# Residual loads moved to Pool's queue, and unit 1's first copies moved from ScalarE to DVE

### What is the reference?

```python
def _gn(v, G=32, eps=1e-5):
    g = v.reshape(B_, H_, W_, G, C_ // G)
    m = jnp.mean(g, axis=(1, 2, 4), keepdims=True)
    s = jnp.var(g, axis=(1, 2, 4), keepdims=True)
    return ((g - m) / jnp.sqrt(s + eps)).reshape(v.shape)

def _L0_conv_ref(x, h):
    h0 = h[::-1]
    h1 = sign * h                      # sign = -1, +1, -1, ...
    out = x
    for axis in range(1, x.ndim):      # x: (4, 256, 256, 256) f32, NHWC
        s, w = jnp.split(out, 2, axis=axis)
        out = _recon_axis(s, w, h0, h1, axis)   # both upsampled by 2, filtered, added
    return out

x = x + _L0_conv_ref(_gn(x), L0_conv_h)
```

### What does the change do?

Two things change. The residual loads leave SP's queue: the first four are issued by Pool after it has made the coefficient matrices, and each later one behind the store of the unit after its buffer's last. In batch 0 DVE (`put_first`) copies unit 1's channel products to z, with a semaphore of its own (`z_first`), while ScalarE keeps unit 0's; DVE's records of units 8 and 9 move behind all five adds of unit 0. `unit_of` is the inverse of the order in which channel products are made, and the counts on `z_ready` are adapted.

```diff
--- before.py
+++ after.py
@@ -207,6 +207,7 @@
         c_done = sem("c_done")
         stashed = sem("stashed")
         z_ready = sem("z_ready")
+        z_first = sem("z_first")
         hw_done = sem("hw_done")
         added = sem("added")
         shift_shares_ready = sem("shift_shares_ready")
@@ -225,7 +226,13 @@
 
         def z_count(b, k, j):
 
-            return c_count(b, k, j) + b * RANGES
+            if (b, k) == (0, 0):
+                return j + 1
+            return c_count(b, k, j) + (b - 1) * RANGES
+
+        def unit_of(g):
+            b, r = divmod(g, STRIPS * RANGES)
+            return (b, r % 2, r // 2) if r < 2 * RANGES else (b, *divmod(r, RANGES))
 
         def hw_count(b, n, j):
             return (b * STRIPS + n) * RANGES + j + 1
@@ -245,13 +252,6 @@
 
                     sp.wait_ge(extra_used, b)
                 sp.dma_start(x_extra[:, :], extra[b]).then_inc(extra_loaded, 16)
-
-            def load_resid(v):
-                s = v % RS
-                if v >= RS:
-
-                    sp.wait_ge(stored[s], 16 * (v // RS))
-                sp.dma_start(resid[s][:, :], resid_in[v // UNITS, v % UNITS]).then_inc(resid_loaded[s], 16)
 
             for v in range(UNITS):
 
@@ -269,8 +269,6 @@
             sp.dma_start(taps_sb[:, :, :], taps).then_inc(consts_loaded, 16)
             sp.dma_start(masks_sb[:, :], masks).then_inc(consts_loaded, 16)
             sp.dma_start(mean_mat[:, :], ident).then_inc(mean_mat_loaded, 16)
-            for v in range(RS):
-                load_resid(v)
             for v in range(UNITS, RING):
                 load_x(v)
             for v in range(ALL):
@@ -279,8 +277,6 @@
                     load_extra(b + 1)
                 if v + RING < ALL:
                     load_x(v + RING)
-                if v >= 2 and v - 2 + RS < ALL:
-                    load_resid(v - 2 + RS)
 
 
             s = (ALL - 1) % RS
@@ -313,10 +309,17 @@
             third = masks_sb[:, :].rearrange("p (j o) -> p j o", o=1).broadcast_to([P, THIRDS, CO])
             nc.gpsimd.tensor_tensor(m_c[:, :].rearrange("p (j c) -> p j c", c=CO), a_c, third, ALU.mult).then_inc(coef_ready, 1)
 
+            for v in range(RS):
+                pool.dma_start(resid[v][:, :], resid_in[0, v]).then_inc(resid_loaded[v], 16)
             for v in range(ALL - 1):
 
                 pool.wait_ge(added, RANGES * (v + 1))
                 pool.dma_start(out[v // UNITS, v % UNITS], resid[v % RS][:, :]).then_inc(stored[v % RS], 16)
+                if v >= 1 and v - 1 + RS < ALL:
+
+                    s, w = (v - 1) % RS, v - 1 + RS
+                    pool.wait_ge(stored[s], 16 * (w // RS))
+                    pool.dma_start(resid[s][:, :], resid_in[w // UNITS, w % UNITS]).then_inc(resid_loaded[s], 16)
             for s in range(RS):
                 pool.wait_ge(stored[s], 16 * ((ALL - 1 - s + RS - 1) // RS))
 
@@ -352,8 +355,11 @@
                 g = c_count(b, k, j) - 1
                 if g >= BANKS_C:
 
-                    before = g - BANKS_C
-                    pe.wait_ge(z_ready, before + 1 + before // (STRIPS * RANGES) * RANGES)
+                    before = unit_of(g - BANKS_C)
+                    if before[:2] == (0, 1):
+                        pe.wait_ge(z_first, before[2] + 1)
+                    else:
+                        pe.wait_ge(z_ready, z_count(*before))
                 for n in range(PRODUCTS[j]):
                     q = PRODUCT0[j] + n
                     for at in range(0, P, HALF):
@@ -368,7 +374,11 @@
 
             def rows_columns(b, n, j):
 
-                pe.wait_ge(z_ready, z_count(b, n + 1, j))
+                if (b, n) == (0, 0):
+                    pe.wait_ge(z_ready, z_count(0, 0, j))
+                    pe.wait_ge(z_first, j + 1)
+                else:
+                    pe.wait_ge(z_ready, z_count(b, n + 1, j))
                 g = hw_count(b, n, j) - 1
                 if g >= BANKS_HW:
 
@@ -464,7 +474,7 @@
             std(0)
             for b in range(B):
                 for j in range(RANGES):
-                    for k in range(2):
+                    for k in range(1 if b == 0 else 2):
                         put_range(b, k, j)
                     keep_first(b, j)
                 for k in range(2, STRIPS):
@@ -593,6 +603,15 @@
                 dve.wait_ge(mc_done, b + 1)
                 nc.vector.tensor_copy(mc_full[b % 2][:, :], ps_stat[:, 0:N2]).then_inc(mc_ready, 1)
 
+            def put_first(j):
+                dve.wait_ge(c_done, c_count(0, 1, j))
+                src, n = ps_c[(c_count(0, 1, j) - 1) % BANKS_C], WIDTHS[j] * 2
+                to = z[64:128, FIRST[j]:FIRST[j] + WIDTHS[j], :].rearrange("p t (r q c) -> p (t r) q c", r=2, q=2)
+                for q in range(2):
+                    ins = nc.vector.tensor_copy(to[:, :, q, :], src[q * 64:q * 64 + 64, 0:n * CO].rearrange(
+                        "p (n c) -> p n c", c=CO))
+                ins.then_inc(z_first, 1)
+
             def add_range(b, n, j):
                 v = b * UNITS + n
                 if j == 0:
@@ -629,18 +648,22 @@
             variance(0)
             scale_matrix(0)
             matrix_out(0)
+            for j in range(2):
+                put_first(j)
             for b in range(B):
                 following = b + 1 < B
                 for n in range(STRIPS):
                     ahead = n == SUMS_UNIT and following
                     for j in range(RANGES):
                         add_range(b, n, j)
+                        if (b, n) == (0, 0) and j + 2 < RANGES:
+                            put_first(j + 2)
                         if ahead and j == 2:
                             variance(b + 1)
                             scale_matrix(b + 1)
                         if following and n == SUMS_UNIT + 1 and j == 0:
                             matrix_out(b + 1)
-                        if following:
+                        if following and (b, n) != (0, 0):
                             for u in STATS[n]:
 
                                 for piece in (range(2 * j, min(2 * j + 2, RANGES)) if u + 1 == UNITS else (j,)):
@@ -649,6 +672,10 @@
                             sum_moments(b + 1)
                         if following and n == SHIFT_AT and j == 2:
                             pick_shift(b + 1)
+                    if (b, n) == (0, 0):
+                        for j in range(RANGES):
+                            for u in STATS[0]:
+                                unit_stats(UNITS + u, j)
                     if n == 0 and following:
                         extra_stats(b + 1)
                     if n + 2 == SHIFT_AT and following:
```

### Where does the old version spend its time?

How to read it: one execution, slowest core, us unless ns; L and a number is a source line. 1 busy time by engine, 2 the same in 40 slices (tenths; PEclk the granted TensorE clock), 3 DMA queues, 4 the chain that set the end, 5 groups by cost and what they waited for, 6 DMA issues and landing times.

```text
span 430.7 us, 14925 instructions; the slowest of 8 cores (420.0 to 430.7 us)
## 1 busy us (share of the span) xinstructions
PE 362.2 (84%) x6200; PEld 347.2 (81%) x6200; DVE 237.9 (55%) x521; ACT 201.2 (47%) x386; POOL 20.3 (5%) x42
## 2 busy tenths in 40 slices
PE   0001997899999989979999979989998899999996
PEld 0001896899999989979999969979998899999995
DVE  3689506895555519597536419596356423333333
ACT  0010098144446695414447685424447594444471
POOL 0000300000000000000000000000000000000000
PEclk9999999899999999999999999999999999999999
DMA  7999999879999799999999899998996555545425
GB/s 225 323 337 328 332 337 322 344 202 330 355 298 300 288 287 301 319 308 354 332 313 318 308 272 289 319 318 302 331 309 229 197 208 202 214 181 208 176 100 197
DMA packets 17058, 120.71 MB, mean 280 GB/s; under 512 B 2400, under 2 KB 2912, under 8 KB 5344
## 3 DMA queue, kind: packets, MB, share of 16 engines
q1 hardware_dynamic: 12528, 87.25, 64.5%
q0 software_dynamic: 4464, 32.51, 18.9%
HBM read 86.20 MB, written 33.55 MB: 278 GB/s over the span
## 4 chain that ended last, share of the span: by engine, by line
PE 56%; DMA 13%; issue 8%; SPq 7%; ACT 7%; DVE 5%; POOL 1%; ACTq 0%; DVEq 0%; POOLq 0%
PE ps_hw L379 41%; PE ps_c L360 14%; DMA x_ring<-x 10%; ACT z L442 7%; DMA masks_sb<-masks 4%; SPq L261 3%; DVE records L489 3%; SPq L263 2%; DVE resid L609 2%; SPq L269 0%; PE ps_stat L327 0%; PE ps_stat L342 0%; POOL taps_sb L301 0%; SPq L268 0%; DVE sums L524 0%
## 5 line engine op out<-in xcount | busy, mean ns | idle before, releaser
L442 ACT ACTIVATE z<-ps_c 64x384 f32<-64x384 f32 (+1 forms) x320 | 162.1, 507 | 162.6 <-PE ps_c L360 157.6
L379 PE MATMUL ps_hw<-m_hw,z 128*64 128x112 f32 (+1 forms) x3296 | 225.6, 265 | 6.7 <-DVE resid L609 3.7
L379 PEld LDWEIGHTS ps_hw<-m_hw,z 128*64 128x64 f32 (+1 forms) x3296 | 214.3, 151 | 12.7 <-issue 8.7
L609 DVE TENSOR_TENSOR resid<-ps_hw,resid 128x496 f32<-128x496 f32 (+2 forms) x160 | 98.8, 618 | 136.9 <-PE ps_hw L379 135.6
L360 PE MATMUL ps_c<-mc_full,x_ring 115*64 115x96 f32 x2816 | 134.6, 248 | 15.0 <-issue 8.4
L360 PEld LDWEIGHTS ps_c<-mc_full,x_ring 115*64 115x64 f32 x2816 | 123.8, 137 | 22.4 <-issue 20.7
L489 DVE BATCH_NORM_STATS2 records<-x_ring 128x6 f32<-128x512 f32 (+1 forms) x192 | 114.6, 637 | 38.8 <-DMA x_ring<-x 38.4
L319 POOL DMA_DIRECT2D out<-resid x31 | 16.7, 537 | 355.1 <-DVE resid L613 355.1
L327 PE MATMUL ps_stat<-shares,ones 128*128 128x18 f32 (+1 forms) x16 | 3.3, 286 | 31.7 <-DVE shares L529 31.7
L327 PEld LDWEIGHTS ps_stat<-shares,ones 128*128 128x128 f32 x16 | 2.6, 204 | 32.4 <-issue 31.8
L387 PE MATMUL ps_hw<-ones 128*128 128x128 f32 x64 | 10.3, 337 | 10.6 <-DVE records L489 10.6
(11 more groups left out here) (27 smaller groups left out, 22.4 us busy)
## 6 DMA issues: line engine op xcount, KB each, us to landing
x_ring<-x SPq DMA_DIRECT2D x24, 1408.0 KB, 13.7
resid<-resid_in SPq DMA_DIRECT2D x32, 1024.0 KB, 9.6
out<-resid POOLq DMA_DIRECT2D x31, 1024.0 KB, 10.1
x_extra<-extra SPq DMA_DIRECT2D x4, 1504.0 KB, 15.6
x_ring<-x SPq DMA_DIRECT2D x8, 640.0 KB, 20.7
x_ring<-x SPq DMA_DIRECT2D x6, 768.0 KB, 20.0
x_ring<-x SPq DMA_DIRECT2D x2, 512.0 KB, 21.7
out<-resid SPq DMA_DIRECT2D x1, 608.0 KB, 3.3
```

What stands on the lines that cost most here:

```text
L379: mm = nc.tensor.matmul(ps_hw[g % BANKS_HW][at:at + step, i * OWN:i * OWN + N1], z[:, FIRST[j] + i, at:at + step], m_hw[:, (n + 1) % 2, :] ...
L442: ins = nc.scalar.activation(to[:, :, q, :], src[q * 64:q * 64 + 64, 0:n * CO].rearrange("p (n c) -> p n c", c=CO), ACT.Copy)
L609: ins = nc.vector.tensor_tensor(r, src[:, 0:size], r, ALU.add)
```

### How long did it take before?

| | |
|---|---|
| time, median of 3 runs | 432.0 us (429.59 to 433.53) |
| profiled execution's own time | 432.2 us |
| span of the profiled core (slowest of 8; 420.0 to 430.7) | 430.7 us |
| PE busy | 362.2 us (84%) |
| PE weight loads busy | 347.2 us (81%) |
| DVE busy | 237.9 us (55%) |
| ACT busy | 201.2 us (47%) |
| POOL busy | 20.3 us (5%) |
| chain that ended last | PE 56%, DMA 13%, issue 8%, SPq 7%, ACT 7%, DVE 5% |
| PE idle, released by DVE shares L529 (start) | 31.7 us |
| PE idle, "issue" before L360 | 8.4 us in 4 waits |
| PE idle before L360, released by ACT z L442 | 5.7 us in 23 waits |
| PE idle before L379, released by DVE resid L609 | 3.7 us in 4 waits |
| bytes moved | 120.71 MB, mean 280 GB/s |
| x load, 1408 KB, issue to landing | 13.7 us (median of 24) |
| residual load, 1024 KB, issue to landing | 9.6 us (median of 32) |
| store, 1024 KB, issue to landing | 10.1 us (median of 31) |

### Faster or slower?

Slower: a run takes 2.3% more time than it did.

| | before | after |
|---|---|---|
| time, median | 432.8 us (429.59 to 433.89) | 442.4 us (440.67 to 443.54) |
| ratio | | 1.023, 95% interval 1.018 to 1.028 |
| profiled span, slowest core | 430.7 us (core 4) | 439.1 us (core 7) |
| mean of the 8 profiled spans | 426.0 us | 434.6 us |

The account below looks back on a forecast made before the run. The prediction took TensorE to bound the kernel from about 53 us on, with the DMA engines almost as full. Gains of 4 + 0.5 + 2 = 6.5 us, less about 0.5 for late residuals, took 432.0 to 426 us, range 419 to 433.

Parts of the forecast that it names:

- 4 us gained at the start of batch 0: Start of batch 0: unit 1's copies on DVE and unit 0's adds freed bring rows earlier; about 1 us returns, 4 us gained.
- unit 1's rows 4 to 5 us earlier, with 0.5 us of clock back: Batch 0: unit 1's rows, at 77.25 us, come 4 to 5 us earlier; of the slow clock afterwards 0.5 us is recovered.
- the first add slips from 58.5 to 60 us: Start of batch 0: residuals 0 to 3 share with units 8 and 9, so the first add may slip to about 60 us.
- 2 us from x that arrives sooner: Transfer queues: x lands 3 to 4 us sooner; half of TensorE's idle time at 181 and 277 us is counted, 2 us.
- The way to the other side that was named: Residuals and stores in one queue delay x and themselves; adds holding TensorE's banks cost 3 us in three batches: 435 us.

### Why was the prediction wrong?

The prediction was 426 us, faster by 6 us; the kernel became 2.3% slower, 442.4 us.

**The main cause.** The move of the residual loads behind the stores on Pool's queue is the whole loss: with that move alone the kernel took 444.3 us (ratio 1.028), with DVE's copies of unit 1 and its postponed statistics alone 431.9 us (0.9985). About half of the loss comes from issuing each load at the same time as a store. The change did this for 77% of the later loads, the kernel before for 11%. With the load held back by one range, and queue, transfers and end unchanged, the time fell from 446.4 to 439.8 us on one chip, on which the kernel before took 434.6 us (ratios 1.022 and 1.012), and TensorE's idle time without a releaser from 13.4 to 8.5 us a core; with the load held back by three ranges the ratio was 1.010. Put on SP's hardware queue, but together with the stores, the loads gave 11.3 us of that idle time, against 6.5 us on SP's queue in their old order.

These waits are waits for instructions: they end 0.9 to 1.8 us after an instruction packet, and all 67 of 0.4 us or more (35 before) stand at the same place, 187 above a multiple of 256, in the count of TensorE's instructions, of which one packet brings 256. The packets came later than before, 3.9 us instead of 3.2 us after TensorE had begun the 256 ahead of them, and 2.4 instead of 1.0 us from 340 us on (1.6 us with the load one range later). The Trainium skill, page "Runtime: NRT & Kernel Launch", section "Instruction fetch mechanics", says that each sequencer refills its instruction buffer in blocks of 16 KiB over a DMA queue of its own and that the cost is mostly hidden; the profile after agrees on the blocks (50 packets, 0.82 MB), but here 67 waits on 8 cores were not hidden.

That a packet is late because it waits behind the 2 MB burst is inferred. For it speaks that 100 of 375 packets start 6 to 8 us behind a load, where the burst ends, and 36 before. Against it speaks that it is still 63 and 80 with the load one and three ranges later, and that the load three ranges later, in batch 3 2.3 us ahead of the next store, had few of these waits there (0.4 us a core) though its burst was nearly as long. Whether distance or phase counts stays open. So does the rest of the loss: of the 1.2% that spaced loads still cost, the longer end of the program (below) is 0.5%, and no run separates what remains; between 150 and 250 us spacing left the waits as they were.

**The end.** The forecast had no term for it. Pool's last instruction, a DRAIN, took 5.2 us after 63 transfers and 2.6 us after 31; before, it hid behind the last store's landing, and now it ends the program. From the last add to the end it is 5.0 us where it was 2.9: 2.1 us of the 8.6 us by which the cores' mean span grew. Spacing the loads did not take it back: with the load one or three ranges later it stayed at 5.2 to 5.3 us.

**The step "4 us gained at the start of batch 0".** This step failed. ScalarE's share fell to 1.09 + 0.95 us a range as forecast, and unit 0's store was issued 3.3 us earlier (73.8 against 77.1 us, mean of the cores), because its adds no longer stood behind the statistics of units 8 and 9. But unit 0's rows were not done 2.5 us earlier: TensorE ended them at 72.4 us where it had been 71.9. The forecast also let only 1 us go back where unit 1's adds stand behind the postponed statistics; DVE needs 6.67 us for these and 3.69 us for those of the extra rows, in one piece (core 7), so that unit 1's first add came at 83.3 us where it had been at 81.5 (means), and unit 1's store 1.4 us later than before. With DVE's part alone it was the same: rows at 71.7 us, 3.9 us gained at unit 0, 2.3 us lost by unit 1. The 4 us were worth 0.

**The step "unit 1's rows 4 to 5 us earlier, with 0.5 us of clock back".** They started 0.9 us earlier (77.2 against 78.2 us, mean of the cores), and 1.2 us earlier with DVE's part alone (76.9). The granted clock from 77.3 to 90 us rose from 0.87 to 0.98 in the mean of the cores, but low stretches still come elsewhere: 5.6 us at the lower level a core after, 7.3 us before.

**The step "the first add slips from 58.5 to 60 us".** It slipped from 59.8 to 64.5 us in the mean of the cores, when residual 0 landed, on engines that the four residuals shared with units 8 and 9. The direction was right, 4.6 us where 1.5 was forecast, and it does not matter: with the first four loads back on SP's queue the kernel still took 441.2 us.

**The step "2 us from x that arrives sooner".** The mean time from issue to landing of the 24 whole x loads fell from 14.5 to 13.8 us, not by 3 to 4 us. The idle time of TensorE that this was to fill, 2.4 us at 181 and 1.9 us at 277 us, was that of core 4; the mean of the cores was 0.8 us in both windows, and after the change it was 0.5 and 0.9 us. So the term was worth about nothing. Idle time without a releaser, which the whole change raised by 4.0 us a core and the move of the loads alone by 5.8 us, had no term, although the page before showed it (8.4 us in four waits). The forecast asked what the move would do for bandwidth, and not what two megabytes at one instant do to everything else on the engines.

**The way to the other side that was named** (residuals late, adds holding TensorE's banks for 3 us a batch, 435 us) had the right side and the wrong mechanism. Apart from residual 0 every residual was there 4.4 us or more before its first add in the profiled run, and TensorE's idle time released by adds grew by 1.1 us only.

### What carries over to other kernels?

The moment at which a transfer is issued can be a cost by itself, even where the DMA engines are only half busy, as in batch 3 here: a load tied to "right behind the store" makes one burst of two transfers, and here TensorE, with the longest instruction stream, paid 2.6 us a core for it. Space them by a progress semaphore, and do not let a store whose data are ready stand behind a wait for the store before it to land (469.2 us here). Idle time without a releaser is a term of the sum, not a constant; look at what the instruction queue does at the end of such waits, and count instructions. Work postponed on an engine comes back in one piece: ask who stands behind it. A wait read on the slowest core is that core's: look at the others before you count it as the kernel's.

### What did the runs show of the hardware?

- Pool's DRAIN at the end of the block took 2.60 us after 31 transfers of its queue, 4.88 us after 59, and 5.21 us after 63: about 83 ns for each transfer issued, though all of them had landed before it began.
- In ten executions of nine kernels all 585 waits of TensorE of 0.4 us or more without a releaser (from 60 us on; 35 before, 67 after) stood at the same place in the count of its instructions, 187 above a multiple of 256, and a packet of 16 KiB (16,384 bytes) on the instruction queue came for every 255 or so.
- 67 waits of TensorE of 0.4 us or more without a releaser, on 8 cores, each ended 1.0 to 1.6 us after an instruction packet had landed; in batch 3, with the DMA engines only half busy, they came to 2.6 us a core with loads and stores issued together, and to none with the load one range later.
